# Graph attention on one core: two gathering passes or one pass with a running maximum

### What does this kernel compute?

```python
def _L0_gnn_ref(x, edge_index, Wk, bk, Wq, bq, Wv, bv, Wff, bff):
    ...
    K = (x @ Wk + bk).reshape(-1, H, DK)
    Q = (x @ Wq + bq).reshape(-1, H, DK)
    V = (x @ Wv + bv).reshape(-1, H, DV)
    senders, receivers = (edge_index[0], edge_index[1])
    att = jnp.einsum('mhd,mhd->mh', Q[receivers], K[senders]) / np.sqrt(DK).astype(np.float32)
    att = jnp.exp(att + 3.0 - att.max())
    ssum = jax.ops.segment_sum(att, receivers, num_segments=N)
    denom = ssum[receivers]
    att = jnp.where(denom == 0, 0.0, att / jnp.where(denom == 0, 1.0, denom))
    msg = att[..., None] * V[senders]
    agg = jax.ops.segment_sum(msg, receivers, num_segments=N)
    return agg.reshape(-1, H * DV) @ Wff + bff
...
    x = x + _L0_gnn_ref(_layernorm(x, axis=-1), edge_index, L0_gnn_Wk, L0_gnn_bk, L0_gnn_Wq, ...)
    x = x + _L0_ffn_ref(_layernorm(x, axis=-1)[None], L0_ffn_Wa, L0_ffn_ba, L0_ffn_Ws, L0_ffn_bs)[0]
    x = x + _L1_gnn_ref(_layernorm(x, axis=-1), edge_index, L1_gnn_W1, ...)
    x = x + _L1_ffn_ref(_layernorm(x, axis=-1)[None], L1_ffn_w_gate, L1_ffn_w_up, L1_ffn_w_down)[0]
    return x
```

### What was edited?

One pass takes the place of three phases. K and V lie side by side in memory, so that one indirect DMA brings 128 rows of 4 KB; the ring has eight buffers. Each slot of the loop works on several steps at once: scores of step s, weighting of step s-4 (VectorE) and s-5 (ScalarE), sums of step s-5. For every four steps ("macro") the largest score is found over the partitions (VectorE, a transposition on TensorE, VectorE), joined with the maximum so far, and spread over the partitions by a small matmul; the exponentials use it, and the accumulator of the macro's first step is rescaled by `alpha`. The first 128 rows of V of a step are weighted by one VectorE operation, the other 128 by eight ScalarE operations, one for each head. A note of the maximum in force is kept for each tile and corrected after the pass.

```diff
-RING = 4
+MAC = 4
...
-    k_d, v_d = dram("k_d", [N, D]), dram("v_d", [N, D])
+    kv_d = dram("kv_d", [N, 2 * D])
...
-        e9 = gb("e9", [P, SC * (H + 1)])
+        q = gb("q", [P, NT * D])
+        project(nc, sb_in, ident, eps, x, q, Wq, bq, Wk, bk, Wv, bv, kv_d, pos, edge_src, edge_dst,
+                slot_src, slot_dst)
+        adjacency(nc, sb_in, ident, slot_src, slot_dst, bucket, adj_d)
         acc = gb("acc", [P, NT * AW])
-        project(nc, sb_in, ident, eps, x, acc, e9, Wq, bq, Wk, bk, Wv, bv, k_d, v_d,
-                pos, edge_src, edge_dst, slot_src, slot_dst)
-        adjacency(nc, sb_in, ident, slot_src, slot_dst, bucket, adj_d)
-        score_pass(nc, sb_in, ident, iota_t, slot_src, slot_dst, step_tile, e9, acc, k_d, landed)
-        softmax_weights(nc, sb_in, slot_dst, e9, acc)
-        aggregate(nc, sb_in, "att", iota_t, slot_src, slot_dst, step_tile, v_d, acc, e9, landed)
-        after_attention(nc, sb_in, ident, eps, x, Wff, bff, nibble_w, acc, dis, x2_d, g_d)
+        rescale = gb("rescale", [P, NT])
+        attention(nc, sb_in, ident, iota_t, slot_src, slot_dst, step_tile, q, acc, rescale, kv_d, landed)
+        after_attention(nc, sb_in, ident, eps, x, Wff, bff, nibble_w, acc, rescale, q, dis, x2_d, g_d)
...
-                sp.dma_start(k_d[i * T:(i + 1) * T, :], kv[0:T, s, 0, :]).then_inc(kv_out[s], 16)
-                sp.dma_start(v_d[i * T:(i + 1) * T, :], kv[0:T, s, 1, :]).then_inc(kv_out[s], 16)
...
+                sp.dma_start(kv_d[i * T:(i + 1) * T, :], kv[0:T, s].rearrange("p c d -> p (c d)")).then_inc(kv_out[s], 16)
...
-            nc.gpsimd.memset(e9[:], 1.0)
...
+def steps(eng, tail, slot):
+    for u in range(U):
+        slot(0, u)
+    with eng.Fori(0, NS - 2 * U + 1, U) as i:
+        for u in range(U, 2 * U):
+            slot(i, u)
+    for n in range(NS, NS + tail):
+        slot(0, n)
+def live(i, u):
+    return not isinstance(i, int) or 0 <= i + u < NS
+def macro(i, u):
+    return i // MAC + u // MAC
+def attention(nc, sb_in, ident, iota_t, slot_src, slot_dst, step_tile, q, acc, rescale, kv_d, landed):
+    NM = NS // MAC
+    SCALE = DH ** -0.5
+    LOW = -1e30
+    HALF = NT // 2 * AW
+    with phase(nc, landed, 32 * NS // U) as sem, ExitStack() as ph:
         sb = sb_in(ph)
...
+        index = sb("t_index", [P, 2, 2 * MAC], U32)
+        kv = sb("t_kv", [P, U, 2, 2 * D])
+        off = sb("t_off", [P, 2, 2, T])
+        oh = sb("t_oh", [P, U, 2, T])
+        ohT = sb("t_ohT", [P, 2, 2 * P])
+        e = sb("t_e", [P, U * 2, H + 1])
+        empty = sb("t_empty", [P, SC])
+        one = sb("t_one", [1, P])
+        top = sb("t_top", [P, 2])
+        here = sb("t_here", [1, 2])
+        run = sb("t_run", [1, 2])
+        shift = sb("t_shift", [P, 2])
+        alpha = sb("t_alpha", [P, 2])
+        final = sb("t_final", [P, 1])
+        psQ = ph.enter_context(nc.psum_tensor("t_psQ", [P, 2, 2, D], F32))
+        psA = ph.enter_context(nc.psum_tensor("t_psA", [P, 2, D], F32))
+        psE = ph.enter_context(nc.psum_tensor("t_psE", [P, 512], F32))
+        psT = ph.enter_context(nc.psum_tensor("t_psT", [P, 512], F32))
...
         block = ph.enter_context(nc.Block())
         @block.gpsimd
         def _(pool):
...
+            def gather(i, u):
+                if u % MAC == 0:
+                    pool.wait_ge(index_ready, macro(i, u) + 1)
+                    pool.sem_inc(turn, 1)
+                if not isinstance(i, int) or i + u >= U:
+                    pool.wait_ge(summed, i + u - U + 1)
+                    pool.sem_inc(turn, 1)
+                for h in range(2):
+                    col = 2 * (u % MAC) + h
+                    nc.gpsimd.indirect_dma_start(
+                        kv[:, u % U, h, :], None, kv_d,
+                        bass.IndirectOffsetOnAxis(ap=index[:, u // MAC % 2, col:col + 1], axis=0)
+                    ).then_inc(landed[u % U], 16)
+                if isinstance(i, int) and i + u == U - 1:
+                    nc.gpsimd.memset(acc[:, HALF:NT * AW], 0.0).then_inc(cleared, 1)
+            steps(pool, 0, gather)
         @block.scalar
         def _(act):
...
+            def stage(i, u):
+                nc.scalar.copy(index[:, u // MAC % 2, :], slot_src[:, bass.ds((i + u) * 2, 2 * MAC)]
+                               ).then_inc(index_ready, 1)
+            def turn_onehots(i, u):
+                act.wait_ge(ohT_psum, i + u + 1)
+                if not isinstance(i, int) or i + u >= 2:
+                    act.wait_ge(q_ready, i + u - 1)
+                nc.scalar.copy(ohT[0:T, u % 2, :], psT[0:T, 0:2 * P]).then_inc(ohT_ready, 1)
+            def hots(i, u):
+                act.wait_ge(off_ready, i + u + 1)
+                if not isinstance(i, int) or i + u >= U:
+                    act.wait_ge(summed, i + u - U + 1)
+                nc.scalar.activation(oh[:, u % U], off[:, u % 2], ACT.Relu, scale=-1.0, bias=1.0).then_inc(oh_ready, 1)
+            def weights(i, u):
+                m, b = macro(i, u), u // MAC % 2
+                act.wait_ge(spread, m + 1)
+                nc.scalar.mul(shift[:, b:b + 1], psT[:, 256:257], -SCALE).then_inc(shift_ready, 1)
+                act.wait_ge(shift_ready, m + 1)
+                w = e[:, 2 * MAC * b:2 * MAC * (b + 1), 0:H]
+                nc.scalar.activation(w, w, ACT.Exp, bias=shift[:, b:b + 1], scale=SCALE)
+                nc.scalar.activation(alpha[:, b:b + 1], shift[:, 1 - b:2 - b], ACT.Exp, bias=shift[:, b:b + 1],
+                                     scale=-1.0).then_inc(w_ready, 1)
+            def weigh(i, u):
+                if u % MAC == 0:
+                    act.wait_ge(w_ready, macro(i, u) + 1)
+                k = 2 * (u % U) + 1
+                for h in range(H):
+                    rows = kv[:, u % U, 1, D + h * DH:D + (h + 1) * DH]
+                    t = nc.scalar.mul(rows, rows, e[:, k, h:h + 1])
+                t.then_inc(half_ready, 1)
+            def note_shift(i, u):
+                b = u // MAC % 2
+                tile = act.value_load(step_tile[0:1, bass.ds(i + u, 1)], min_val=0, max_val=NT - 1)
+                if not isinstance(i, int) or i + u:
+                    act.wait_ge(noted, i + u)
+                nc.scalar.copy(rescale[:, bass.ds(tile, 1)], shift[:, b:b + 1]).then_inc(noted, 1)
+            def slot(i, u):
+                if u % MAC == 1 and live(i, u - MAC - 1):
+                    weights(i, u - MAC - 1)
+                if u % MAC == 0 and live(i, u + MAC):
+                    if not isinstance(i, int) or i + u:
+                        act.wait_ge(prod, i + u)
+                    stage(i, u + MAC)
+                if live(i, u + 2):
+                    distances(nc, off, iota_t, slot_dst, i + u + 2, u % 2).then_inc(off_ready, 1)
+                if live(i, u + 1):
+                    turn_onehots(i, u + 1)
+                if live(i, u + 2):
+                    hots(i, u + 2)
+                if live(i, u - 5):
+                    weigh(i, u - 5)
+                    note_shift(i, u - 5)
+            stage(0, 0)
             for b in range(2):
                 distances(nc, off, iota_t, slot_dst, b, b).then_inc(off_ready, 1)
...
+                hots(0, b)
             turn_onehots(0, 0)
...
+            act.wait_ge(cleared, 2)
+            steps(act, 5, slot)
+            act.wait_ge(final_ready, 1)
+            act.wait_ge(noted, NS)
+            nc.scalar.activation(rescale[:], rescale[:], ACT.Exp, bias=final[:], scale=-1.0)
         @block.tensor
         def _(pe):
...
+            def transposes(i, u):
+                pe.wait_ge(oh_ready, i + u + 1)
+                if not isinstance(i, int) or i + u:
+                    pe.wait_ge(ohT_ready, i + u)
                 for h in range(2):
...
+                    t = nc.tensor.transpose(psT[0:T, h * P:(h + 1) * P], oh[:, u % U, h, :], ident[:])
                 t.then_inc(ohT_psum, 1)
+            def expand(i, u):
+                tile = pe.value_load(step_tile[0:1, bass.ds(i + u, 1)], min_val=0, max_val=NT - 1)
+                pe.wait_ge(ohT_ready, i + u + 1)
+                if not isinstance(i, int) or i + u >= 2:
+                    pe.wait_ge(prod, i + u - 1)
+                for h in range(2):
+                    t = nc.tensor.matmul(psQ[:, u % 2, h, :], ohT[0:T, u % 2, h * P:(h + 1) * P],
+                                         q[0:T, bass.ds(tile * D, D)], start=True, stop=True)
+                t.then_inc(q_ready, 1)
+            def turn_top(i, u):
+                b = u // MAC % 2
+                pe.wait_ge(top_ready, macro(i, u) + 1)
+                if not isinstance(i, int) or i + u - 1 > 0:
+                    pe.wait_ge(added, i + u - 1)
+                nc.tensor.transpose(psE[0:1, 128:256], top[:, b:b + 1], ident[:]).then_inc(topT, 1)
+            def spread_top(i, u):
+                b = u // MAC % 2
+                pe.wait_ge(run_ready, macro(i, u) + 1)
```

(185 more changed lines are left out.)

119 lines of the change are left out of this document (4 added, 115 removed).

### What did one profiled run look like?

The page is one execution under the profiler, slowest core; times in us unless marked ns, Lnnn a source line. Parts: engine busy times, 40 slices in busy tenths (PEclk is TensorE's granted clock), DMA queues, the critical chain, the costliest instruction groups (busy, mean ns, idle before and its releaser), DMA issues. The chain is left out here.

```text
span 4716.3 us, 62555 instructions
## 1 busy us (share of the span) xinstructions
PE 3724.3 (79%) x16522; PEld 2595.4 (55%) x16524; DVE 2596.9 (55%) x5243; ACT 1144.7 (24%) x2812; POOL 1071.2 (23%) x1007
## 2 busy tenths in 40 slices
PE   0188886677888847787865963998999899599999
PEld 0155553333444424444433223888888789589988
DVE  9787777887999966666668023343234221422221
ACT  0000002554555533343321321111111000212111
POOL 0000000005777767777744000000000000000000
PEclk9999998999999989999988986999999999799999
DMA  3110000336777756666631006557557555300100
GB/s 122 48 58 27 27 27 27 149 136 198 210 210 209 208 122 174 174 186 179 181 86 33 0 31 226 148 178 251 177 161 241 181 151 157 115 28 31 39 24 22
DMA packets 263450, 584.30 MB, mean 124 GB/s; under 512 B 32389, under 2 KB 127749, under 8 KB 261783
## 3 DMA queue, kind: packets, MB, share of 16 engines
q1 hardware_dynamic: 189079, 339.26, 22.1%
q0 software_dynamic: 74240, 243.33, 18.4%
HBM read 468.90 MB, written 113.56 MB: 124 GB/s over the span
## 5 line engine op out<-in xcount | busy, mean ns | idle before, releaser
L1825 PE MATMUL psA<-adj,x_hi 125*128 125x500 f32 (+1 forms) x2100 | 775.2, 369 | 134.0 <-DMA adj<-adj_d 133.6
L1825 PE MATMUL psA<-adj,x_lo 125*128 125x500 f32 (+1 forms) x2100 | 772.2, 368 | 0.0
L1123 PE MATMUL att_ps<-att_msg,att_oh 128*125 128x512 f32 x928 | 457.4, 615 | 191.0 <-DVE acc L1141 150.3
L920 POOL DMA_INDIRECT att_rows<-v_d,att_index x464 | 542.4, 1169 | 146.7 <-issue 134.7
L920 POOL DMA_INDIRECT krows<-k_d,landeddex x464 | 439.0, 946 | 481.3 <-issue 458.7
L992 PE MATMUL psQ<-acc,ohT 125*128 x928 | 457.3, 615 | 83.9 <-DVE prod L1006 78.2
L1825 PEld LDWEIGHTS psA<-adj,x_hi 125*128 125x128 f32 x2100 | 398.7, 190 | 185.2 <-DMA adj<-adj_d 136.5
L1103 DVE TENSOR_TENSOR att_msg<-att_rows,e 128x1024 f32<-128x1024 f32 x232 | 284.8, 1227 | 270.5 <-DMA att_rows<-v_d,att_index 270.2
L1825 PEld LDWEIGHTS psA<-adj,x_lo 125*128 125x128 f32 x2100 | 398.9, 190 | 46.3
L1919 DVE TENSOR_TENSOR z_lo<-psA,z_hi 128x500 fp32r<-128x500 f32 (+1 forms) x84 | 46.4, 615 | 601.6 <-ACT z_hi L1873 601.6
L1123 PEld LDWEIGHTS att_ps<-att_msg,att_oh 128*125 128x125 f32 x928 | 156.2, 188 | 319.3 <-issue 182.5
(11 more groups left out here) (390 smaller groups left out, 6938.3 us busy)
## 6 DMA issues: line engine op xcount, KB each, us to landing
adj<-adj_d SPq DMA_DIRECT2D x300, 250.0 KB, 2.7
adj<-adj_d SPq DMA_DIRECT2D x225, 188.0 KB, 2.4
adj_d<-slab SPq DMA_DIRECT2D x4, 6250.0 KB, 17.1
adj_d<-slab SPq DMA_DIRECT2D x3, 4700.0 KB, 15.8
member<-key_d SPq DMA_DIRECT2D x8, 1664.0 KB, 19.6
hi_d<-st_hi SPq DMA_DIRECT2D x50, 256.0 KB, 2.0
lo_d<-st_lo SPq DMA_DIRECT2D x50, 256.0 KB, 2.3
x_hi<-hi_d SPq DMA_DIRECT2D x10, 1280.0 KB, 10.3
```

Source lines behind the costliest of these rows:

```text
L920: nc.gpsimd.indirect_dma_start(buf[:, u % RING, h * D:(h + 1) * D], None, rows_d, bass.IndirectOffsetOnAxis(ap=index[:, u // RING, col:col ...
L1123: t = nc.tensor.matmul(ps[0:T, b, 0:D], oh[:, b, h, :], rhs, start=(h == 0), stop=(h == 1))
L1825: t = nc.tensor.matmul(psA[:, f, 0:w], xs[k][0:T, s, f * P:(f + 1) * P], ring[0:T, n % AR, 0:w], start=(s == 0 and k == 0), stop=(s == NT ...
```

### What were the times without the change?

| | |
|---|---|
| time, median of 3 runs | 4715.24 us (4711.92 to 4731.34) |
| profiled execution: time, span in the trace | 4718.18 us, 4716.3 us |
| busy share of the span | TensorE 79%, its weight loads 55%, VectorE 55%, ScalarE 24%, GpSimd 23% |
| score pass | about 1,083 to 1,683 us of the span: 600 us |
| softmax phase, until VectorE's first weighting | 1,683 to 1,715 us: 32 us |
| weighting pass | 1,715 to 2,403 us: 688 us |

### What did the forecast say?

A loop between TensorE and ScalarE, 4.7 us, plus 0.4 us for the maximum was put at 5.15 us a step, 1,195 us; with 45 us more, 1,240 instead of 1,320 us. Forecast 4,635 us, range 4,525 to 4,750.

### Faster or slower?

New time over old: 0.9674, so faster.

| | before | after |
|---|---|---|
| time, median of 4 runs | 4720.05 us | 4567.51 us (4564.44 to 4568.40) |
| span in the trace | 4716.3 us | 4566.3 us |
| attention stretch, last matmul before it to first VectorE operation behind it | 1324.0 us | 1177.4 us |
| one step, mean | 2.53 + 2.96 us | 4.93 us |

The ratio is 0.9674 (95% interval 0.9651 to 0.9697): 153 us less. The attention stretch accounts for 147 us of the 150 us by which the spans differ. Mean steps are the time from VectorE's first multiplication of a pass to its last (after: 1093.74 to 2232.76), over 231 steps.

A forecast was written before the change was run, and what follows sets the result against it.

The forecast's parts named there:

- What bounds the kernel before: Attention before: score pass 2.5 us a step, VectorE 92% busy; weighting about 2.9 us, TensorE and gather sharing the load.
- the 1,320 us of before: Attention stretch before the change, from the table of stages: 600 + 32 + 688 = 1,320 us.
- the fewer gathers: Merged step: gathering costs GpSimd fewer, larger transfers; no time saving was given for this.
- The loop: Merged step: TensorE's second wide matmul waits for ScalarE's half, then small matmuls, transposes, copy, one-hots, eight multiplications: 4.7 us.
- the 0.15 us allowed for signals: Merged step: last term, 0.15 us, in the 4.7 us chain through ScalarE and TensorE.
- The running maximum: Merged pass, once in four steps: spread, shift, exponentials, distances not overlapped add about 1.6 us, 0.4 us a step.
- The sum: Attention stretch: 5.15 us a step, 1,195 us, plus 45 us: 1,240 us instead of 1,320, 80 us less.
- Filling and draining: Merged pass, outside its steps: clearing, filling and draining add 45 us.
- the ordinary step: Merged step without the running maximum's share: 4.7 us, set by the chain through ScalarE and TensorE.
- The slower way: Merged step: small ScalarE operations don't overlap, 0.34 us each; step 5.75 us, time near 4,775 us; slower 0.19.

### Why was the prediction right, and its size too small?

**The main cause.** Before, GpSimd issued 928 gathers without a pause, one every 1.25 us in the score pass and every 1.47 us in the mean of the weighting pass (1.17 + 0.30), and that set the step of both passes (2.53 and 2.96 us, 5.49 us together). The change brings K and V in one row of 4 KB, needs 464 gathers, and so takes this limit away: the merged step of 4.93 us makes 0.56 x 232 = 130 us of the 147 us by which the attention stretch shrank. In the old two-pass kernel with one wide gather a step and pass, 464 in all, the time fell by 232 us, from 4713 to 4481 us (this kernel leaves out that the right rows come to the second half of the slots; bytes and all other work are as before). When these 464 gathers were cut into 928 of 64 rows, rows and bytes unchanged, 161 of the 232 us came back: it is the number of instructions that counts.

Halving the number is not all of the gain. In the changed kernel with K and V gathered apart again, 928 in all, GpSimd was again without a pause and the time rose from 4568 to 4632 us, but that is still 81 us under the 4713 us of the kernel before. There the 928 gathers kept GpSimd busy for 906 us, before for 981 us. What a gather costs depends on what VectorE does: in the weighting pass before, 234 of 464 gathers started while VectorE multiplied V by the weights; they lasted 1.39 us in the mean, and nearly all with a clear overlap (193 of 201) ended 0.80 to 0.83 us after that multiplication. The other 230 lasted 0.95 us. In the changed kernel, where VectorE weights half of V, 100 of 464 were held so; with all of V on VectorE again 217, and the mean gather grew from 1.00 to 1.19 us. VectorE's multiplication of the scores, as long but with one operand in the accumulation memory PSUM, held none: gathers that started under it lasted 0.95 us.

The Trainium skill, page "Perfetto Trace Analysis", section "DMA Instruction — SWDGE (GPSIMD)", says that the span of such an instruction ends when the descriptors are written, not when the data have moved. The traces agree: where VectorE does not hold them, gathers of 128 rows take 0.95 us with rows of 2 KB and 0.94 us with rows of 4 KB. The Trainium skill, page "DMA: Bandwidth & Descriptors", section "Anatomy of one DMA — SWDGE (gpsimd) path", calls the generation of descriptors small and puts most of a DMA's fixed time on the receipt that the last byte has landed. That is about one DMA's delay; for a row of them the 1.25 us on GpSimd were the limit here.

**What bounds the kernel before.** The prediction named VectorE, 92% busy, for the score pass, and TensorE with the gather for the weighting pass. This step failed: a GpSimd 76% and 80% busy was full, since each gather was followed by 0.30 us of issuing that doesn't count as busy. The sum was not harmed, because the 1,320 us of before were read from the timeline (1,324 us measured), but the gain was not explained: the fewer gathers entered no term of the sum.

**The loop.** The forecast was 4.7 us for the chain of ScalarE's half, TensorE's second wide matmul, small matmuls and transposes, and ScalarE's copy, one-hots and eight multiplications. Here it is in the timeline after:
```profile
1614.20 2.00 ACT L997 ACTIVATE t_kv<-t_kv,t_e 128x64 f32<-128x64 f32 x8
...
1616.26 0.29 PEld L1075 LDWEIGHTS t_psA<-t_kv,t_oh 128*125 128x125 f32 x2 [0.93 <-ACT t_kv L997]
...
1617.22 0.50 PE L1082 MATMUL t_psE<-t_e,t_oh 128*125 128x9 f32 x4
...
1617.58 0.46 PE L1042 MATMUL t_psT<-ident,t_oh 128*125 128x128 f32 x2
...
1618.08 0.37 ACT L973 COPY t_ohT<-t_psT 125x256 f32<-125x256 f32 x1 [1.20 <-PE t_psT L1042]
...
1618.34 0.41 ACT L979 ACTIVATE t_oh<-t_off 128x250 f32<-128x250 f32 x1
...
1618.66 2.00 ACT L997 ACTIVATE t_kv<-t_kv,t_e 128x64 f32<-128x64 f32 x8
```
From the eight multiplications at 1614.20 to those at 1618.66 are 4.46 us, and each link starts when the one before ends: multiplications done at 1616.20, weight load for the second wide matmul at 1616.26, copy at 1618.08. The multiplications take 2.00 us (2.1 forecast), their end to the copy 1.88 us (1.85), copy to multiplications 0.58 us (0.60); the 0.15 us allowed for signals was nearly all too much. With the multiplications put ahead of the copy, one step in four fell from 4.46 to 4.10 us (between VectorE's score multiplications), with TensorE's work unchanged: the loop, and not a full TensorE, had set it. The kernel's time fell by only 14 to 21 us, because the steps around the running maximum stayed as long as they were.

**The running maximum.** Forecast: 1.6 us once in four steps. The step with the exchange:
```profile
1603.68 2.00 ACT L997 ACTIVATE t_kv<-t_kv,t_e 128x64 f32<-128x64 f32 x8
...
1607.39 0.38 PE L1066 MATMUL t_psT<-t_run,t_one 1*128 1x1 f32 x2
1607.81 0.17 ACT L984 ACTIVATE t_shift<-t_psT 128x1 f32<-128x1 f32 x1 [2.04 <-PE t_psT L1066]
1608.01 0.35 ACT L987 ACTIVATE t_e<-t_e,t_shift 128x64 f32<-128x64 f32 x1
...
1608.21 0.45 PE L1042 MATMUL t_psT<-ident,t_oh 128*125 128x128 f32 x2 [0.45 <-ACT t_shift L984]
...
1609.03 0.35 ACT L973 COPY t_ohT<-t_psT 125x256 f32<-125x256 f32 x1
...
1609.59 2.01 ACT L997 ACTIVATE t_kv<-t_kv,t_e 128x64 f32<-128x64 f32 x8
```
It lasts 5.91 us between multiplications (1603.68 to 1609.59), 1.45 us more. ScalarE waits 2.04 us for the spread maximum, and TensorE's transposes wait for the shift (0.45 us). Without the exchange (a constant shift of 0 in the exponential, no maxima) the mean step fell from 4.93 to 4.44 us, 0.49 us a step or 1.95 us in four, and the time by 119 us. So this term was somewhat too small.

**The sum.** 5.15 us a step were forecast, 4.93 us measured: 0.22 x 232 = 51 us. Filling and draining took 1177.4 - 232 x 4.93 = 34 us in place of 45 us. With the 4 us of before these are 66 of the 73 us by which the gain of 153 us exceeds the forecast of 80 us. The term that was mis-sized is the ordinary step (4.7 forecast, 4.44 in the mean without the exchange), against which the maximum's error went the other way (0.40 forecast, 0.49 measured). The forecast's own terms make 4.7 + 0.4 = 5.10 us and not 5.15; the 0.05 us more are 12 of the 51 us and have no source.

**The slower way.** The strongest other way, a slower kernel of about 4,775 us, was that the eight multiplications would not overlap and take 0.34 us each. That did not happen: each lasts 0.336 us, but eight take 2.00 us. The head-by-head weighting itself matters little: with all of V on VectorE the kernel took 4595 us against 4568 us.

**Where the rest went.** Halving the gathers was worth 232 us in the two-pass kernel, the change 153 us. The merged step, 4.93 us, is longer than the two unhindered steps of the two-pass kernel, 2.26 us and about 2.2 us (507.5 us from first to last weighting over 231 steps). Without the exchange of the maximum the one pass took 4448 us, under the two passes' 4481 us. The exchange is what the one pass gives back.

### What carries over to other kernels?

An engine that issues transfers and shows 76% can be full: before naming another limit, look at its timeline for equal distances between starts, and add the gap marked "issue" to each instruction. Gathers were paid for here by the instruction on the engine that issues them, so what is gathered by the same index belongs side by side, where one gather brings it all. When instructions of one shape differ in length, put their starts beside what the other engines do at that time. In a step that runs in a software pipeline, add the links of the loop that leaves an engine and comes back to it (here within 6% of the ordinary step), and price a rare exchange across all engines by itself: here it took 1.95 us in four steps, 119 us in all.

### What was not expected of the hardware?

- Halving the rows of a gather (128 to 64) shortened it by only 0.05 us (0.95 to 0.90 us), and doubling the bytes of a row (2 to 4 KB) did not lengthen it (0.95 and 0.94 us).
- The gathers of the weighting pass before lasted 1.17 us in the mean, those of the score pass 0.95 us, with the same shape. The long ones start while VectorE multiplies V by the weights, two operands in the on-chip memory SBUF, and end about 0.8 us after it; under the multiplication of the scores, with one operand in PSUM, none is longer. That the place of the operands makes the difference was not tried by itself.
